# Four tiles of sparse attention in one loop turn, and the division one step earlier

## The chip, the cores and the metric

The kernel runs on one core of a Trainium2 chip. The metric is the device time of one execution in microseconds; the figure for the kernel before is the median of three runs. One further execution was profiled, and every row of the trace comes from it.

## The reference

Two blocks in a row, each an attention plus a mixture of experts. The change lies in the first attention alone. It works on x of 4 batches x 1024 tokens x 256, normalized, and computes two things for every token:

```
scores = einsum('bhqd,bhkd->bhqk', q, k) / sqrt(hd)      # 16 heads of 16
vals, idx = top_k(scores, 16)
sparse = zeros.at[rows, idx].set(vals)                   # all other scores become 0
out = softmax(sparse) @ v ; out @ Wo + bo

scores = einsum('bhsd,btd->bhst', Q, Kc) * scale         # 4 dense heads of 64,
out = softmax(scores) @ Vc                               # one compressed key and value
```

## The kernel before

`attend` handles the attention in **tiles** of 128 query rows: 8 tiles per batch, 32 in all. A tile has 20 **units**, one per head: four blocks of four sparse heads and one dense head. A unit is a 128 x 1024 array of scores.

Each engine runs its own program, written as a software pipeline by `long_ticks` (line 110): a list of pairs (lag, step). In **step** n of the pipeline an engine does each item for unit n - lag, in the order of the list. What an engine does for a unit:

- TensorE: scores (lag 0), turn (6: eight 128 x 128 transposes of the weights into the two PSUM banks `pT`), outputs1 and outputs0 (9 and 8, at the last unit of a block), and at a tile's last unit turn_back (10: six transposes of the tile's output into the same `pT`, L698).
- ScalarE: copy of the scores out of PSUM (0, L718), exponential with its sum (5, L729), copy of the turned weights out of `pT` (6, L740), at a tile's last unit outputs_out (9, L748) and the two store DMAs (13).
- VectorE, for a sparse unit: MAX8 (0, L775), match-replace (0, L799) and, one step later, MAX8 of the rest (1, L807) and the mask of the first 288 columns (1, L786). For a dense unit: a maximum (0, L794) and its negative (1, L783). At a tile's last unit divide (10): wait for turn_back, reciprocal of the sums (L814), two multiplications out of `pT` (L818, L822), which free `pT`.
- GpSimd: the mask of the other 736 columns (0, L847 and L850), after VectorE's L807.
- SP: loads of keys, queries and values, and one zero fill per tile of a later buffer.

Order within an engine is program order; between engines semaphores. A turn needs `pT` free, so behind turn_back TensorE stands until the division is done. Two score buffers in PSUM (`pS`), eight of `sb` and `w` and ten of `wT` bound how far an engine runs ahead; `o`, `sums` and `rsum` have two halves, which alternate by tile.

`long_ticks` unrolls `U` steps, two tiles (40 steps), as one **turn**. A batch has ROUNDS = 4 turns. The code of an engine is: the first turn; an outer loop over three batches that holds an inner loop over turns 1 to 3 (its branch is at line 118) and the next batch's first turn, unrolled (branch at line 130); the inner loop once more for the last batch; and the drain. Counts on semaphores that depend on the turn come from registers (`turns_before`, `pT_uses`, `tile`, `unit`, `sparse_no`).

Of the kernel before, what the change touches and what calls it, by code (L numbers as in the profile page):

```python
# [14 lines left out]
P = 128  # L15
BATCH, SEQ, DIM = 4, 1024, 256
TOK = BATCH * SEQ
TILES = TOK // P
# [5 lines left out]
HEADS0, HD0 = 16, 16  # L24
GROUP = 4
# [7 lines left out]
FF0, FF1 = 256, 512  # L33
NEG = -3.0e38
QT = SEQ // P
ROUNDS = QT // 2
SLOTS_MAX = 72
ROWS = SLOTS_MAX * P
FILL = 11
# [443 lines left out]
def attend(nc, scr, ident, rs2, stacks):  # L483
# [6 lines left out]
    with Stage(nc, "at") as s:  # L490
        s.sems.extend(stacks.kq_in)
        q, k, kq_in = stacks.q, stacks.k, stacks.kq_in
        BLKU = GROUP + 1
        TU = GROUPS * BLKU
        U = 2 * TU
        BU = QT * TU
        WIDE = P // GROUP
        R, RT = 8, 10
# [10 lines left out]
        sums = s.sb("sums", [P, 2, TU])  # L509
        rsum = s.sb("rsum", [P, 2, TU])  # L510
        oT = s.sb("oT", [P, 2, BANK])
        o = [s.sb(f"o{j}", [P, 2, DIM]) for j in range(2)]
        pS = s.ps("pS", [P, 2, SEQ])
# [10 lines left out]
        exped = s.sem("exped")  # L524
# [7 lines left out]
        stored = [s.sem(f"stored{j}") for j in range(2)]  # L532
# [8 lines left out]
        def dense(k):  # L541
            return k % BLKU == GROUP
# [9 lines left out]
        def unit(bi, r, k):  # L552
            return (bi * ROUNDS + r) * U + k

        def tile(bi, r, k):
            return (bi * ROUNDS + r) * 2 + k // TU

        def turns_before(bi, r, k, phase):


            n = (bi * ROUNDS + r) * (U + 2) + k + (k > TU + 3)
            return n if phase == "first" or k > 3 else n - 1

        def pT_uses(bi, r, k, phase):


            return (bi * ROUNDS + r) * (U + 2) + (TU + 4 if k < TU else U + 1 if phase == "drain" else U + 1 + 4)

        def sparse_no(bi, r, k):
            return (bi * ROUNDS + r) * (2 * HEADS0) + k // BLKU * GROUP + k % BLKU  # L570

        def order(k):
            return (k // BLKU * GROUP + k % BLKU) % 2
# [2 lines left out]
        def _(e):  # L576
# [12 lines left out]
            def start(bi, early):  # L589
# [9 lines left out]
                load_q2(bi * QT, 1)  # L599
                e.wait_ge(av, bi * (GR * ROUNDS) + GR)  # L600
                e.sem_inc(passed, 1)
# [18 lines left out]
        @b.tensor  # L620
        def _(e):
            e.sem_inc(scored, TU)
            e.sem_inc(turned, 2 * R)
            e.sem_inc(av, GR)
            e.sem_inc(back, 1)

            def scores(bi, r, u, phase):
                n = unit(bi, r, u)
                blk = u % TU // BLKU
                h = blk * GROUP + u % BLKU  # L630
                if phase in ("first", "open") and u < TU:
                    if u % BLKU == 0:
                        e.wait_ge(kq_in[blk], 16 * 2 * STACKED * (bi + 1))
                    if u == GROUP:
                        e.wait_ge(kc_in, 16 * (bi + 1))
                if dense(u) and blk % 2 == 0:
                    e.wait_ge(q2_in[blk // 2], 16 * (tile(bi, r, u) + 1))
                e.wait_ge(copied, n + 1)
                for c in range(SEQ // BANK):
                    keys = slice(c * BANK, (c + 1) * BANK)  # L640
                    if dense(u):
                        rows = slice(HD1 * (blk % 2), HD1 * (blk % 2) + HD1)
                        m = e.matmul(pS[:, u % 2, keys], q2[rows, blk // 2, :], kc[rows, keys], start=True, stop=True)  # L643
                    else:
                        m = e.matmul(pS[:, u % 2, keys], q[:, h, bass.ds((r * 2 + u // TU) * P, P)], k[:, h, keys],  # L645
                                     start=True, stop=True)
                m.then_inc(scored, 1)

            def turn(bi, r, u, phase):
                n, before = unit(bi, r, u), turns_before(bi, r, u, phase)  # L650
                e.wait_ge(exped, n + 1 + R)
                for j in range(2):
                    e.wait_ge(pT_free[j], before + 1)
                    for c in range(4 * j, 4 * j + 4):
                        m = e.transpose(pT[:, j, (c % 4) * P:(c % 4 + 1) * P], w[:, u % R, c * P:(c + 1) * P], ident[:])  # L655
                    m.then_inc(turned, 1)

            def outputs(bi, r, u, phase, half):
                if u not in closers:
                    return  # L660
                if phase in ("first", "open") and u == closers[0] and half == 0:
                    e.wait_ge(v_in, 32 * (bi + 1))
                    e.wait_ge(pad, 1)
                if u % TU in (GROUP - 1, 2 * BLKU - 1) and half == 0:
                    e.wait_ge(oT_ok, tile(bi, r, u) + 1)
                e.wait_ge(pT_free[half], turns_before(bi, r, u, phase) + 2)
                blk = u % TU // BLKU
                for c in range(half * QT // 2, (half + 1) * QT // 2):
                    for j in range(2 if dense(u) else GROUP):
                        if dense(u):  # L670
                            slot = (u - BLKU * (1 - j)) % RT
                            out = pO[HD1 * j:HD1 * (j + 1), 1, blk // 2 * P:(blk // 2 + 1) * P]
                            vals = vc[:, c, :]
                        else:
                            slot, h = (u - (GROUP - 1) + j) % RT, blk * GROUP + j
                            out = pO[WIDE * j:WIDE * (j + 1), 0, blk * P:(blk + 1) * P]
                            vals = v[:, c, h * HD0:h * HD0 + WIDE]
                        m = e.matmul(out, vals, wT[:, slot, c * P:(c + 1) * P], start=(c == 0), stop=(c == QT - 1),  # L678
                                     skip_group_check=True)
                if half == 1:  # L680
                    m.then_inc(av, 1)

            def outputs0(bi, r, u, phase):
                outputs(bi, r, u, phase, 0)

            def outputs1(bi, r, u, phase):
                outputs(bi, r, u, phase, 1)

            def turn_back(bi, r, u, phase):
                if u % TU != TU - 1:  # L690
                    return
                t = tile(bi, r, u)
                before = pT_uses(bi, r, u, phase)
                e.wait_ge(oT_ok, t + 1 + 1)
                for j in range(2):
                    e.wait_ge(pT_free[j], before + 1)
                    for g in range((GROUPS, 2)[j]):
                        m = e.transpose(pT[:, j, g * P:(g + 1) * P], oT[:, j, g * P:(g + 1) * P], ident[:])  # L698
                m.then_inc(back, 1)

            long_ticks(e, BATCH, ROUNDS, U, [(0, scores), (6, turn), (9, outputs1), (8, outputs0), (10, turn_back)])

        @b.scalar
        def _(e):
# [15 lines left out]
            def exp(bi, r, u, phase):  # L720
                n = unit(bi, r, u)
                e.wait_ge(dmask, n + 1 + R)
                e.wait_ge(pmask, 2 * n + 2 + 2 * R)
                if dense(u):
                    e.wait_ge(turned, 2 * n + 2)
                if u % TU == 0:
                    e.wait_ge(o_ok, tile(bi, r, u) + 1)
                e.sem_inc(passed, 1)
                e.activation(w[:, u % R, :], (sb if dense(u) else w)[:, u % R, :], ACT.Exp,  # L729
                             bias=negm[:, u % R:u % R + 1],  # L730
                             scale=rs2[:, bass.ds(tile(bi, r, u), 1)] if dense(u) else 1.0,
                             accum_out=sums[:, u // TU, u % TU:u % TU + 1]).then_inc(exped, 1)

            def copy_turned(bi, r, u, phase):
                n, g = unit(bi, r, u), (bi * ROUNDS + r) * GR
# [15 lines left out]
            def store(bi, r, u, phase):  # L751
                if u % TU != TU - 1:
                    return
                t = tile(bi, r, u)
                e.wait_ge(o_ok, t + 1 + 2)
                for j in range(2):
                    e.dma_start(scr[f"o{j}"].rearrange("(t p) d -> p t d", p=P)[:, bass.ds(t, 1), :],
                                o[j][:, u // TU].unsqueeze(1)).then_inc(stored[u // TU], 16)

            long_ticks(e, BATCH, ROUNDS, U, [(0, copy), (5, exp), (6, copy_turned), (9, outputs_out), (13, store)])  # L760
            for j in range(2):
                e.wait_ge(stored[j], 32 * (BATCH * ROUNDS + 1))

        @b.vector
        def _(e):
# [43 lines left out]
            def divide(bi, r, u, phase):  # L809
                if u % TU != TU - 1:  # L810
                    return
                t, half = tile(bi, r, u), u // TU
                e.wait_ge(back, t + 1 + 1)
                e.reciprocal(rsum[:, half, :], sums[:, half, :]).then_inc(divided, 1)  # L814
                e.wait_ge(stored[half], 32 * (bi * ROUNDS + r + 1))
                e.wait_ge(divided, t + 1)
                rb = rsum[:, half, :].rearrange("p (b u) -> p b u", u=BLKU)
                e.tensor_tensor(o[0][:, half, :].rearrange("p (b j d) -> p b j d", b=GROUPS, j=GROUP),  # L818
# [8 lines left out]
                    e.wait_ge(pT_free[j], pT_uses(bi, r, u, phase) + 2)  # L827
                e.sem_inc(o_ok, 1)

            long_ticks(e, BATCH, ROUNDS, U, [(0, first_eight), (1, threshold), (0, without), (1, mask), (10, divide)])  # L830

        @b.gpsimd
        def _(e):
# [1278 lines left out]
```

## Time and profile before

| | |
|---|---|
| median of 3 runs | 3738.91 us (3735.26 to 3739.15) |
| the profiled execution | 3736.99 us, its span 3735.2 us |
| mean granted TensorE clock | 0.895 |
| VectorE busy in the span | 2903.6 us (78%) |
| TensorE / ScalarE / GpSimd | 2950.5 / 2403.5 / 2429.0 us |

The page's forty slices of the span, VectorE and the granted clock in tenths:

```profile
DVE  5599999999999999999999999965633355455444
PEclk9888898888989898898888889888999978899999
```

A digit is the busy share of 93.4 us. The attention is the stretch of nines. In the rows below PE is TensorE, PEld its weight load, DVE is VectorE, ACT ScalarE, POOL GpSimd. In a timeline a row gives the start, the duration, the engine, the line, the operation and its operands, and in square brackets how long the engine was idle before it and what ended that. A "q" behind an engine is its sequencer. A wait for several semaphores is put down to the one that came last; an engine named there may have been done long before.

### The profile page before, as it was taken

What the parts mean: (1) busy time and instruction counts of PE and PEld (TensorE: products, weight loads), DVE (VectorE), ACT (ScalarE), POOL (GpSimd) and SP (SyncE); (2) the same over time, 40 slices, a digit from 0 to 9 for tenths busy, and PEclk for the clock granted to TensorE, in tenths of its full rate; (3) what the DMA queues carried; (4) which work ended last, traced back from release to release, by engine and by line L of the source; (5) the groups of instructions that cost most, each with busy time, mean ns of one, the idle gap of its engine ahead of it and who ended that gap; (6) DMA issues with size and microseconds to landing.
All of it is one profiled execution on the core that took longest, in us unless ns stands there. A gap on an engine that the chain in (4) does not pass through costs nothing. (4 is left out here: it accounts for less than half of the span.)

```text
span 3735.2 us, 79330 instructions
## 1 busy us (share of the span) xinstructions
PE 2950.5 (79%) x22624; PEld 2046.3 (55%) x22625; DVE 2903.6 (78%) x5191; ACT 2403.5 (64%) x4110; POOL 2429.0 (65%) x1422
## 2 busy tenths in 40 slices
PE   8778777787777777777777877777989857699899
PEld 5455544554555455445555545456767644588566
DVE  5599999999999999999999999965633355455444
ACT  3288888888888888888888888863434423122111
POOL 3488888888888888888888888864610056800221
PEclk9888898888989898898888889888999978899999
DMA  6910100410010320001231000114522255522332
GB/s 217 220 33 24 38 22 24 85 46 23 24 38 23 67 66 22 22 25 38 47 70 38 21 22 24 38 42 164 175 79 84 85 203 196 171 67 67 127 118 90
DMA packets 233445, 278.80 MB, mean 75 GB/s; under 512 B 29012, under 2 KB 198740, under 8 KB 232788
## 3 DMA queue, kind: packets, MB, share of 16 engines
q1 hardware_dynamic: 202866, 214.31, 19.8%
q0 software_dynamic: 16384, 48.25, 3.8%
q10 hardware_dynamic: 13794, 11.43, 0.9%
q8 instruction: 186, 3.05, 0.4%
q14 instruction: 215, 1.76, 0.2%
HBM read 136.03 MB, written 137.89 MB: 73 GB/s over the span
## 5 line engine op out<-in xcount | busy, mean ns | idle before, releaser
L847 POOL TENSOR_SCALAR at_w<-at_sb,at_m 128x736 f32<-128x736 f32 x512 | 1113.4, 2175 | 287.8 <-DVE at_m L807 224.8
L655 PE MATMUL at_pT<-ident,at_w 128*128 128x128 f32 x5120 | 816.7, 310 | 460.8 <-ACT at_wT L740 305.8
L655 PEld LDWEIGHTS at_pT<-ident,at_w 128*128 128x128 f32 x5120 | 654.3, 158 | 812.1 <-ACT at_wT L740 484.2
L850 POOL TENSOR_TENSOR at_w<-at_w,at_sb 128x736 f32<-128x736 f32 x512 | 896.7, 1751 | 42.7
L718 ACT ACTIVATE at_sb<-at_pS 128x1024 f32<-128x1024 f32 x640 | 677.3, 1059 | 213.8 <-PE at_pS L645 144.9
L740 ACT ACTIVATE at_wT<-at_pT 128x512 f32<-128x512 f32 x1280 | 718.1, 633 | 124.2 <-PE at_pT L655 124.2
L775 DVE MAX8 at_m<-at_sb 128x8 f32<-128x1024 f32 x512 | 624.7, 1220 | 71.1 <-ACT at_sb L718 57.9
L807 DVE MAX8 at_m<-at_cut 128x8 f32<-128x1024 f32 x512 | 620.3, 1211 | 0.0
L799 DVE MATCH_REPLACE8 at_cut<-at_m,at_sb 128x1024 f32<-128x1024 f32 x512 | 618.8, 1209 | 0.0
L729 ACT ACTIVATE at_w<-at_w,at_negm 128x1024 f32<-128x1024 f32 x512 | 606.3, 1184 | 3.5 <-POOLq L842 2.8
L645 PE MATMUL at_pS<-st_k,st_q 96*128 96x512 bf16 x1024 | 350.2, 428 | 33.0 <-issue 26.9
L678 PE MATMUL at_pO<-at_wT,at_v 128*32 128x128 f32 x8192 | 316.1, 302 | 0.0
L1958 POOL DMA_INDIRECT a_got<-scr_ys,py x64 | 60.8, 950 | 350.2 <-POOLq L59 228.6
L786 DVE SCALAR_TENSOR_TENSOR at_w<-at_sb,at_m 128x288 f32<-128x288 f32 x512 | 276.9, 541 | 0.0
L678 PEld LDWEIGHTS at_pO<-at_wT,at_v 128*32 128x32 f32 x8192 | 236.6, 121 | 57.9 <-issue 52.9
L643 PE MATMUL at_pS<-at_kc,at_q 64*128 64x512 f32 x512 | 255.3, 619 | 12.0 <-DMA at_kc<-scr_kcT 12.0
L1511 PE MATMUL e_pH<-w,e_xT 128*128 x864 | 241.6, 415 | 12.9 <-POOL w L1468 6.1
L1732 POOL DMA_INDIRECT p_got<-scr_ys,py x64 | 61.0, 954 | 275.2 <-POOLq L59 251.8
L1511 PEld LDWEIGHTS e_pH<-w,e_xT 128*128 128x128 f32 x864 | 156.2, 191 | 63.4 <-issue 32.7
L1533 PE MATMUL e_pY<-w,e_hT 128*128 x1296 | 189.6, 291 | 0.5 <-issue 0.3
L1533 PEld LDWEIGHTS e_pY<-w,e_hT 128*128 128x128 f32 x1296 | 163.4, 189 | 2.0 <-issue 1.1
L729 ACT ACTIVATE at_w<-at_sb,at_negm,rs 128x1024 f32<-128x1024 f32 x128 | 161.7, 1263 | 0.0
(264 smaller groups left out, 3800.2 us busy)
## 6 DMA issues: line engine op xcount, KB each, us to landing
scr_xs<-at_zero SPq DMA_DIRECT2D x28, 1408.0 KB, 5.9
e_xb<-scr_xs SPq DMA_DIRECT2D x144, 128.0 KB, 2.0
scr_ys<-e_yb SPq DMA_DIRECT2D x144, 128.0 KB, 1.7
st_q<-scr_qP SPq DMA_DIRECT2D x96, 128.0 KB, 4.8
st_k<-scr_kP SPq DMA_DIRECT2D x96, 128.0 KB, 6.8
scr_o<-at_o ACTq DMA_DIRECT2D x64, 128.0 KB, 1.8
rt_o<-scr_o SPq DMA_DIRECT2D x16, 512.0 KB, 4.7
e_raw<-in_e_w POOLq DMA_DIRECT2D x16, 512.0 KB, 4.8
```

The costliest lines, as they stand in the source:

```text
L655: m = e.transpose(pT[:, j, (c % 4) * P:(c % 4 + 1) * P], w[:, u % R, c * P:(c + 1) * P], ident[:])
L678: m = e.matmul(out, vals, wT[:, slot, c * P:(c + 1) * P], start=(c == 0), stop=(c == QT - 1), skip_group_check=True)
L718: e.activation(sb[:, u % R, :], pS[:, u % 2, :], ACT.Copy).then_inc(copied, 1)
L729: e.activation(w[:, u % R, :], (sb if dense(u) else w)[:, u % R, :], ACT.Exp, bias=negm[:, u % R:u % R + 1], scale=rs2[:, bass.ds(tile(bi, ...
L740: e.activation(wT[:, u % RT, j * BANK:(j + 1) * BANK], pT[:, j, :], ACT.Copy).then_inc(pT_free[j], 1)
L775: e.max(m8[:, z, 0:8], sb[:, z, :]).then_inc(dve, 1)
L799: e.match_replace(cut[:, order(u), :], m8[:, z, 0:8], sb[:, z, :], NEG).then_inc(dve, 1)
L807: e.max(m8[:, z, 8:16], cut[:, order(u), :]).then_inc(thr_ok, 1)
L847: e.tensor_scalar(w[:, z, CUT:], sb[:, z, CUT:], m8[:, z, TOPK - 1:TOPK], None, ALU.is_ge).then_inc(pmask, 1)
L850: e.tensor_tensor(w[:, z, CUT:], w[:, z, CUT:], sb[:, z, CUT:], ALU.mult).then_inc(pmask, 1)
L1511: m = e.matmul(pH[j][:], xT[:, j, px, c, :], w1[:, pw, bass.ds(x, 1), c, :].rearrange("p x f -> p (x f)"), start=(i == 0 and c == 0), stop ...
L1533: m = e.matmul(pY[j][:], hT[:, j, ph, f, :], w2[:, pw, bass.ds(x, 1), f, :].rearrange("p x d -> p (x d)"), start=(f == 0 and i == 0), stop ...
```

## The change

A turn holds four tiles instead of two, so U is 80 and ROUNDS is 2: the inner loop has turn 1 alone. The division moves from lag 10 to lag 9: VectorE does it at the end of the step before, ahead of the next step's L807, L794 and L786. All counts are written for AT_ONCE tiles, and the halves alternate by `u // TU % 2`. The pipeline's other lags, the buffers and the loads stay.

```
+AT_ONCE = 4
+ROUNDS = QT // AT_ONCE                      # was QT // 2
-        U = 2 * TU
+        U = AT_ONCE * TU
...
         def turns_before(bi, r, k, phase):
-            n = (bi * ROUNDS + r) * (U + 2) + k + (k > TU + 3)
+            n = (bi * ROUNDS + r) * (U + AT_ONCE) + k + max(k - 4, 0) // TU
...
         def pT_uses(bi, r, k, phase):
-            return (bi * ROUNDS + r) * (U + 2) + (TU + 4 if k < TU else U + 1 if phase == "drain" else U + 1 + 4)
+            n = (bi * ROUNDS + r) * (U + AT_ONCE) + k // TU
+            return n + (U if phase == "drain" else k // TU * TU + TU + 4)
...
-                t, half = tile(bi, r, u), u // TU
+                t, half = tile(bi, r, u), u // TU % 2
                 e.wait_ge(back, t + 1 + 1)
                 e.reciprocal(rsum[:, half, :], sums[:, half, :]).then_inc(divided, 1)
-                e.wait_ge(stored[half], 32 * (bi * ROUNDS + r + 1))
+                e.wait_ge(stored[half], 32 * ((bi * ROUNDS + r) * (AT_ONCE // 2) + u // TU // 2 + 1))
...
-            long_ticks(e, BATCH, ROUNDS, U, [(0, first_eight), (1, threshold), (0, without), (1, mask), (10, divide)])
+            long_ticks(e, BATCH, ROUNDS, U, [(0, first_eight), (1, threshold), (0, without), (1, mask), (9, divide)])
```

## Rows read from the trace of the kernel before

**Rows 1.** Busy time by stretch, the attention: length, busy us (instructions), granted clock, DMA.

```profile
170.00:2510.00 2340.00, 1774.81 (x17080) 1183.71 (x17080) 2236.49 (x3416) 1998.54 (x3261) 2001.56 (x1026) 0.87 0.14 37
```

**Rows 2.** Waits of VectorE, 272.16 to 2490 us: total, times, longest.

```profile
DVE at_m L775 <- ACT at_sb L718: 47.3, 40, 4.0
...
DVE at_m L775 <- issue: 3.3, 1, 3.3
```

**Rows 3.** Busy time by stretch, division to division, no branch taken (PE, PEld, DVE, ACT, POOL).

```profile
491.31:562.98 71.67, 53.94 (x534) 36.21 (x534) 70.00 (x108) 62.48 (x102) 62.58 (x33) 0.90 0.08 27
709.22:780.98 71.76, 57.04 (x534) 37.97 (x534) 70.01 (x108) 62.51 (x103) 62.55 (x33) 0.86 0.40 79
...
2088.02:2159.70 71.68, 57.29 (x534) 38.13 (x534) 70.01 (x109) 62.47 (x103) 62.56 (x33) 0.86 0.08 27
```

**Rows 4.** The same for the eight stretches with a taken inner branch, and their sum.

```profile
415.51:491.31 75.80, 56.06 (x534) 36.84 (x534) 70.09 (x108) 63.28 (x104) 62.55 (x33) 0.86 0.08 26
562.98:637.54 74.56, 54.23 (x534) 35.77 (x534) 70.09 (x109) 62.56 (x102) 62.53 (x33) 0.89 0.08 27
...
sum 596.75, PE 438.58 PEld 290.28 DVE 560.78 ACT 501.85 POOL 500.44; mean PE 54.82 PEld 36.29 DVE 70.10 ACT 62.73 POOL 62.55
```

**Rows 5.** Timeline of VectorE at a taken inner branch.

```profile
451.97 0.64 DVE L786 SCALAR_TENSOR_TENSOR at_w<-at_sb,at_m 128x288 f32<-128x288 f32 x1
456.57 1.23 DVE L775 MAX8 at_m<-at_sb 128x8 f32<-128x1024 f32 x1 [3.96 <-ACT at_sb L718]
```

**Rows 6.** Timeline of VectorE where the inner branch (at 744.87) falls through.

```profile
745.68 0.65 DVE L786 SCALAR_TENSOR_TENSOR at_w<-at_sb,at_m 128x288 f32<-128x288 f32 x1
746.25 1.21 DVE L775 MAX8 at_m<-at_sb 128x8 f32<-128x1024 f32 x1
```

**Rows 7.** The instructions of line 118: duration in ns (least/median/most), first and last start.

```profile
L118 PEldq COMPARE_BRANCH  x12: 83/3562/3842, 446.4 to 2484.2; - x12
...
L118 DVEq COMPARE_BRANCH  x12: 55/63/76, 451.2 to 2488.8; - x12
```

**Rows 8.** Timeline of all engines around the division at 2159.70.

```profile
2156.17 1.03 PE L698 MATMUL at_pT<-ident,at_oT 128*128 128x128 f32 x6 [1.93 <-ACT at_wT L740]
2156.47 0.51 DVE L786 SCALAR_TENSOR_TENSOR at_w<-at_sb,at_m 128x288 f32<-128x288 f32 x1
...
2156.89 1.22 DVE L807 MAX8 at_m<-at_cut 128x8 f32<-128x1024 f32 x1
...
2159.70 0.27 DVE L814 RECIPROCAL at_rsum<-at_sums 128x20 f32<-128x20 f32 x1
...
2160.55 1.97 PE L655 MATMUL at_pT<-ident,at_w 128*128 128x128 f32 x8 [2.49 <-DVE at_o L818]
2161.15 1.23 DVE L775 MAX8 at_m<-at_sb 128x8 f32<-128x1024 f32 x1 [0.32 <-DVE at_o L822]
...
2163.55 1.03 ACT L718 ACTIVATE at_sb<-at_pS 128x1024 f32<-128x1024 f32 x1 [0.39 <-PE at_pS L645]
...
2164.72 1.23 DVE L775 MAX8 at_m<-at_sb 128x8 f32<-128x1024 f32 x1 [0.72 <-ACT at_sb L718]
```

**Rows 9.** Timeline of TensorE, the turn-back of the tile divided at 562.98.

```profile
556.88 0.93 PE L698 MATMUL at_pT<-ident,at_oT 128*128 128x128 f32 x6 [1.93 <-ACT at_wT L740]
```

**Rows 10.** Timeline of TensorE and VectorE in the last tile.

```profile
2504.12 0.87 PE L698 MATMUL at_pT<-ident,at_oT 128*128 128x128 f32 x6 [0.97 <-ACT at_oT L749]
2505.03 0.28 DVE L814 RECIPROCAL at_rsum<-at_sums 128x20 f32<-128x20 f32 x1 [14.60 <-PE at_pT L698]
```

**Rows 11.** Timeline of GpSimd and ScalarE, the mask and the exponential of one unit.

```profile
2136.41 1.75 POOL L850 TENSOR_TENSOR at_w<-at_w,at_sb 128x736 f32<-128x736 f32 x1
...
2141.49 1.30 ACT L729 ACTIVATE at_w<-at_w,at_negm 128x1024 f32<-128x1024 f32 x1
```

More of the change, by code:

```diff
@@ L35 @@
 QT = SEQ // P
-ROUNDS = QT // 2
+AT_ONCE = 4
+ROUNDS = QT // AT_ONCE
 SLOTS_MAX = 72
@@ L555, in tile @@
         def tile(bi, r, k):
-            return (bi * ROUNDS + r) * 2 + k // TU
+            return (bi * ROUNDS + r) * AT_ONCE + k // TU
         def turns_before(bi, r, k, phase):
-            n = (bi * ROUNDS + r) * (U + 2) + k + (k > TU + 3)
+            n = (bi * ROUNDS + r) * (U + AT_ONCE) + k + max(k - 4, 0) // TU
             return n if phase == "first" or k > 3 else n - 1
         def pT_uses(bi, r, k, phase):
-            return (bi * ROUNDS + r) * (U + 2) + (TU + 4 if k < TU else U + 1 if phase == "drain" else U + 1 + 4)
+            n = (bi * ROUNDS + r) * (U + AT_ONCE) + k // TU
+            return n + (U if phase == "drain" else k // TU * TU + TU + 4)
         def sparse_no(bi, r, k):
-            return (bi * ROUNDS + r) * (2 * HEADS0) + k // BLKU * GROUP + k % BLKU
+            return (bi * ROUNDS + r) * (AT_ONCE * HEADS0) + k // BLKU * GROUP + k % BLKU
         def order(k):
@@ L644, in scores @@
                     else:
-                        m = e.matmul(pS[:, u % 2, keys], q[:, h, bass.ds((r * 2 + u // TU) * P, P)], k[:, h, keys],
+                        m = e.matmul(pS[:, u % 2, keys], q[:, h, bass.ds((r * AT_ONCE + u // TU) * P, P)], k[:, h, keys],
                                      start=True, stop=True)
@@ L731, in exp @@
                              scale=rs2[:, bass.ds(tile(bi, r, u), 1)] if dense(u) else 1.0,
-                             accum_out=sums[:, u // TU, u % TU:u % TU + 1]).then_inc(exped, 1)
+                             accum_out=sums[:, u // TU % 2, u % TU:u % TU + 1]).then_inc(exped, 1)
             def copy_turned(bi, r, u, phase):
@@ L757, in store @@
                     e.dma_start(scr[f"o{j}"].rearrange("(t p) d -> p t d", p=P)[:, bass.ds(t, 1), :],
-                                o[j][:, u // TU].unsqueeze(1)).then_inc(stored[u // TU], 16)
+                                o[j][:, u // TU % 2].unsqueeze(1)).then_inc(stored[u // TU % 2], 16)
             long_ticks(e, BATCH, ROUNDS, U, [(0, copy), (5, exp), (6, copy_turned), (9, outputs_out), (13, store)])
             for j in range(2):
-                e.wait_ge(stored[j], 32 * (BATCH * ROUNDS + 1))
+                e.wait_ge(stored[j], 32 * (TILES // 2 + 1))
         @b.vector
```

## The prediction

> **What bounds the kernel now.** The page comes first: its forty slices show VectorE at nine tenths or more from the third slice to the twenty-sixth, and no other engine there above eight. That stretch is the sparse attention, and the change touches nothing else. Its window row gives 2340 us, with VectorE busy 2236 of them, ScalarE 1999, GpSimd 2002 and TensorE 1775 [rows 1]. So the question is not how busy VectorE is but where the last hundred microseconds sit. The waits of VectorE between the first tile's division and the last loop end answer it: 47.3 us in 40 waits of the MAX8 of line 775, which are put down to ScalarE's copy, and one of 3.3 us put down to nothing [rows 2].
>
> The windows from one division to the next (a tile) split these 40. A tile without a taken loop branch lasts 71.67 to 71.76 us, whatever else goes on [rows 3]. Inside it VectorE waits only once for another engine: 0.72 us before the second MAX8 after the division [rows 8]. There are 31 such waits, one behind each division but the last, 31 x 0.72 = 22.4 us. The other nine, 47.3 - 22.4 = 24.9 us, and the one of 3.3 us, stand at the ten taken loop branches: eight of the inner loop (line 118), two of the outer (line 130).
>
> **Part one: four tiles in a turn.** Work per tile stays: 32 tiles of 20 units, the same instructions on each engine, the same loads and stores. Only the branches change. Before, the inner loop runs rounds 1 to 3 in each of four batches and jumps back twice in each: 8 taken branches per engine. After, it runs round 1 alone and jumps back never; the outer loop still jumps back twice. What a taken branch costs VectorE is visible: its last instruction before the jump ends at 451.97 + 0.64 = 452.61, the next MAX8 starts at 456.57 [rows 5]. The label names ScalarE's copy, but that wait is only what the sequencer met first after the jump. Where the same branch falls through, the MAX8 follows with no gap [rows 6]. TensorE shows it on the branch itself, 0.08 us at the least and 3.56 at the median [rows 7].
>
> The price as a whole comes from the tiles. The eight with an inner jump last 596.75 us together [rows 4]; eight that cross from one turn to the next without a jump last 8 x 71.76 = 574.08 [rows 3]. The difference is 22.7 us. VectorE is the bound, so nothing gives that back later, and nothing is hidden behind it: after the removal MAX8 follows directly, as in [rows 6]. The unrolled copies of the body become twice as long, but the engines already run 40 to 80 steps straight through without a gap, so I cost the length at nothing; if that were wrong, the bound is the whole 22.7.
>
> The Trainium skill speaks against this price: "Advanced Engine Details and Errata", section Control Flow Timing, gives a compare-and-branch about 108 ns, by which eight save 0.9 us and the sum would end near 3714. The branch row alone is of that size on VectorE (63 ns), but the idle stretch behind a taken one is not [rows 5, 7]; "Runtime: NRT & Kernel Launch", section Instruction fetch mechanics, says that a taken branch out of the fetched window must wait for a fetch, and the trace agrees with that one.
>
> **Part two: dividing at step nine.** Call the last unit of a tile u. The moved step issues a reciprocal, two multiplications and a semaphore increment on VectorE, no DMA, and it passes no queue of SP or GpSimd. It goes ahead of step u+10, whose unit is dense: L807, L794 and L786 from 2156.89 to 2159.70, 2.81 us [rows 8]. Its own busy time and its 0.32 us wait for its own writes stay.
>
> What goes is the 0.72 us. Its chain: the division frees the two banks pT; TensorE, which stood 2.49 us for them, then turns unit u+5 (2160.55), only then computes the scores of u+12, ScalarE copies them at 2163.55, and the MAX8 of u+12 starts at 2164.72 [rows 8], 5.02 us after the division began. With the division 2.81 us of VectorE's work earlier, VectorE reaches that MAX8 5.02 - 0.72 + 2.81 = 7.11 us after the division began, 2.1 us later than the copy needs. Next in line is VectorE itself, so all 0.72 go.
>
> The price is a wait for the turn-back (L698). Queued behind a waiting division are L807, L794 and L786; GpSimd's mask waits for L807, so lateness passes through one to one. The turn-back ended at 2156.17 + 1.03 = 2157.20 in this tile, one of the late ones; the last instruction of step u+9 hands over at 2156.89, so it would be 0.31 late, and 0.35 with the 0.04 us from its end to the reciprocal in the last tile, where VectorE really waited for it [rows 10]. But that counts from VectorE's position, and the turn-back follows something else. TensorE and ScalarE drive each other in a ring (ScalarE's copy waits for scores, TensorE's transposes for ScalarE) that starts when the division frees pT [rows 8]. GpSimd is ahead of it: the mask that the exponential at 2141.49 needs ended at 2136.41 + 1.75 = 2138.16, 3.33 us before, more than the 2.1 us by which VectorE and GpSimd fall back against the ring [rows 11]. So the ring's length from division to turn-back counts: 2157.20 - 2088.02 = 69.18 us here, and 556.88 + 0.93 - 491.31 = 66.50 in a tile with a higher granted clock (0.90 against 0.86, means over the levels of 1.2 and 2.4 GHz) [rows 3, 9]. After the change VectorE's own tile is 71.68 - 0.72 = 70.96, so the turn-back is there 70.96 - 69.18 - 0.04 = 1.7 us before it is asked for, at the slower clock. I take a wait of 0; the bounds are 0 and 0.35 per tile, and a gain of at most 0.72.
>
> The remaining edits (halves by u // TU % 2, counts on the semaphores) change numbers in instructions that are there anyway, beside VectorE's work of the step: nothing. ScalarE's store at step 13 finds its output earlier. The last tile drains as before, because there the ring alone sets the end.
>
> **Sum.** The profiled execution took 3736.99 us (span 3735.2). 3736.99 - 22.7 - 22.4 = 3691.9, so 3692. The median of the runs is 3738.91, 1.9 above; the runs spread over 3.9, so I leave it at 3692.
>
> **Rivals.**
> - *The turn-back is late at step nine* (it keeps to VectorE's position, not to the last division): 31 x (0.72 - 0.35) = 11.5 instead of 22.4, so 3703; with no gain at all from the move, 3714. For it: 0.31 us late in [rows 8]. Against it: ScalarE and TensorE name each other in their late waits, and GpSimd is 3.33 us ahead.
> - *The stall at the turn is not the jump's*: something else at that place (the copy that the label names) holds VectorE, and it stays: 3736.99 - 22.4 = 3714.6. Against it: the gapless fall-through. That the change does not do what it says belongs here, if the loop of one round still jumped.
> - *Slower: the ring becomes the bound.* The tile right behind a jump has a granted clock of 0.90, the two far from one 0.86 [rows 3]; if evener work without pauses lowers the granted clock further, the ring stretches by 2.68 us for each 0.04. It decides from a ring of 70.9 us on; the gain at the turns is eaten at 71.68 + 22.7/31 - 0.04 = 72.4, 3.2 us over the longest seen here. At 0.80 it is 69.18 + 0.06 x 67 = 73.2 us: 31 x (73.24 - 71.68) - 22.7 = 26 us slower, 3763. Against it: no tile shown is below 0.86, and TensorE's pause at the division only shortens from 3.3 us to about 2.5.
>
> **How the numbers follow.** The forecast has 0.72, with its own range 3686 to 3698 (spread of the runs, and two remaining jumps of 2 to 4 us each). The late turn-back has 0.13, the stall that stays 0.06, the slower ring 0.04, and 0.05 is left for what I do not see, half of it inside no change. The range 3685 to 3714 takes in the first, the second and about half of the third. About 0.2% (7.5 us) is what a measurement of this kernel can tell from no change: faster 0.93, within it 0.03, slower 0.04.
>
> **What would show it.** Right: no taken inner branch; waits of L775 for the copy down from 40 to one or two, all at outer jumps; tiles of 70.9 to 71.1 us; L814 with no idle time before it but in the last tile; the stretch behind the attention unchanged at 1225 us. The first rival shows as idle time of L814 for L698 in most tiles, the second as gaps of 2 to 4 us where a round ends, the third as tiles above 71 us with a clock below 0.86. The prediction is wrong if tiles come out at 71.7 again.

## The result, and the profile after

The changed kernel takes 3685.19 us (median of 4, 3681.67 to 3687.70) against 3738.97; the ratio is 0.9857, 95% interval 0.9845 to 0.9869. Its profiled execution took 3683.12 us, 53.9 less than that of before; 45.1 were forecast. In its rows the lines from 491 on stand two higher (L775 is L777, L786 is L788, L814 is L816), and line 118 is 119, line 130 is 131.

Busy time by stretch, the attention and everything behind it (length, busy us, granted clock, DMA share):

```profile
170.00:2456.00 2286.00, 1765.91 (x17080) 1194.21 (x17080) 2230.62 (x3418) 2001.41 (x3261) 1997.66 (x1024) 0.88 0.15 37
2456.00:3681.30 1225.30, 1032.40 (x4992) 774.78 (x4992) 579.36 (x1558) 353.18 (x755) 369.60 (x356) 0.92 0.38 127
```

The gain lies in the attention. VectorE is busy for 2231 us instead of 2236 [rows 1]: mostly idle time went, and a little busy time.

The waits of VectorE between the first and the last division (total, times, longest):

```profile
DVE at_m L809 <- DVE at_o L824: 9.5, 31, 0.3
DVE at_m L777 <- issue: 3.7, 2, 1.9
DVE at_cut L801 <- issue: 0.5, 2, 0.3
DVE at_negm L800 <- DVE at_m L777: 0.2, 1, 0.2
```

The row of 40 waits for ScalarE's copy [rows 2] is gone. So is any idle time before the reciprocal L816: it is named nowhere. The two waits of 1.8 us are the outer jumps. The own-write wait of 0.3 us has moved with the division, from L775 to L809.

From division to division; the first two without a jump, the third with an outer one:

```profile
1193.01:1263.86 70.85, 54.91 (x534) 36.91 (x534) 69.82 (x108) 62.58 (x102) 62.44 (x33) 0.89 0.39 72
2328.32:2399.07 70.75, 54.38 (x534) 37.30 (x534) 69.79 (x109) 62.48 (x102) 62.43 (x33) 0.89 0.08 26
978.66:1051.44 72.78, 56.12 (x534) 37.20 (x534) 69.90 (x109) 62.84 (x103) 62.43 (x33) 0.88 0.09 28
```

A tile lasts 70.75 to 70.85 us instead of 71.67 to 71.76 [rows 3], 0.92 less, of which 0.2 are busy time (69.8 against 70.0). Two others without a jump last 71.3 and 71.0; in each lies one of the two pauses of 0.3 us before L801 (third row of the waits).

The branch of line 119, formerly 118, now taken by no engine (ns, least/median/most):

```profile
L119 PEldq COMPARE_BRANCH  x4: 74/83/84, 725.5 to 2428.8; - x4
...
L119 DVEq COMPARE_BRANCH  x4: 43/55/59, 732.9 to 2436.5; - x4
```

The timeline around one division of the changed kernel, all engines:

```profile
1258.98 0.93 PE L700 MATMUL at_pT<-ident,at_oT 128*128 128x128 f32 x6 [2.62 <-ACT at_wT L742]
...
1263.86 0.27 DVE L816 RECIPROCAL at_rsum<-at_sums 128x20 f32<-128x20 f32 x1
...
1266.76 2.12 POOL L849 TENSOR_SCALAR at_w<-at_sb,at_m 128x736 f32<-128x736 f32 x1 [0.33 <-PE at_pT L657]
...
1267.59 0.51 DVE L788 SCALAR_TENSOR_TENSOR at_w<-at_sb,at_m 128x288 f32<-128x288 f32 x1
1267.72 1.02 ACT L720 ACTIVATE at_sb<-at_pS 128x1024 f32<-128x1024 f32 x1 [0.39 <-PE at_pS L647]
...
1270.65 0.20 DVE L785 TENSOR_SCALAR at_negm<-at_m,rs 128x1 f32<-128x1 f32 x1
1270.77 1.22 DVE L777 MAX8 at_m<-at_sb 128x8 f32<-128x1024 f32 x1
```

The turn-back ends at 1259.91, 3.95 us before it is asked for; over all tiles but the last it is 1.65 to 4.25 us early, where 1.7 was forecast for the slower clock. The copy of unit u+12 ends at 1268.74, 2.0 us before its MAX8 at 1270.77, which follows L785 with no gap. Of the 0.92 us, 0.72 are the wait. 0.08 are the end of the instruction in front of it: L785 shows 0.20 us, but with a successor at hand that one starts after 0.12. And 0.13 are L788 at 1267.59: 0.51 us, where a dense step's mask otherwise takes 0.64, as the next dense step of this kernel still shows:

```profile
1284.83 0.64 DVE L788 SCALAR_TENSOR_TENSOR at_w<-at_sb,at_m 128x288 f32<-128x288 f32 x1
1285.14 2.32 POOL L849 TENSOR_SCALAR at_w<-at_sb,at_m 128x736 f32<-128x736 f32 x1
```

Here GpSimd starts its mask 0.3 us after VectorE and both take longer (2.32 against 2.12). Behind the division it had started 0.8 us before VectorE: there VectorE's mask runs wholly inside GpSimd's instruction, and neither takes longer.

### The profile page after: what moved, and what is told of

It is laid out like the page before. It is cut to its first block and busy times, and to the rows that moved or that the text cites. A ratio compares the mean times of both kernels' runs of the same rounds, so it can differ in the third digit from the quotient of the medians.

```text
span 3681.3 us, 77265 instructions
## 1 busy us (share of the span) xinstructions
PE 2942.8 (80%) x22624; PEld 2056.4 (56%) x22625; DVE 2895.8 (79%) x5191; ACT 2406.6 (65%) x4110; POOL 2424.5 (66%) x1422
## 5 line engine op out<-in xcount | busy, mean ns | idle before, releaser
L777 DVE MAX8 at_m<-at_sb 128x8 f32<-128x1024 f32 x512 | 624.1, 1219 | 14.3 <-ACT at_sb L720 10.6
L809 DVE MAX8 at_m<-at_cut 128x8 f32<-128x1024 f32 x512 | 620.7, 1212 | 9.5 <-DVE at_o L824 9.5
L801 DVE MATCH_REPLACE8 at_cut<-at_m,at_sb 128x1024 f32<-128x1024 f32 x512 | 618.9, 1209 | 0.5 <-issue 0.5
L731 ACT ACTIVATE at_w<-at_w,at_negm 128x1024 f32<-128x1024 f32 x512 | 605.0, 1182 | 12.0 <-POOLq L844 7.5
L647 PE MATMUL at_pS<-st_k,st_q 96*128 96x512 bf16 x1024 | 340.4, 417 | 11.2 <-ACTq L707 5.7
L788 DVE SCALAR_TENSOR_TENSOR at_w<-at_sb,at_m 128x288 f32<-128x288 f32 x512 | 274.4, 536 | 0.0
L680 PEld LDWEIGHTS at_pO<-at_wT,at_v 128*32 128x32 f32 x8192 | 240.4, 123 | 60.8 <-issue 54.8
L731 ACT ACTIVATE at_w<-at_sb,at_negm,rs 128x1024 f32<-128x1024 f32 x128 | 162.2, 1267 | 0.0
```

Source lines behind the costliest of these rows:

```text
L777: e.max(m8[:, z, 0:8], sb[:, z, :]).then_inc(dve, 1)
L801: e.match_replace(cut[:, order(u), :], m8[:, z, 0:8], sb[:, z, :], NEG).then_inc(dve, 1)
L809: e.max(m8[:, z, 8:16], cut[:, order(u), :]).then_inc(thr_ok, 1)
```

## Experiments

**Each part alone.** The first keeps four tiles in a turn and puts the division back, the second keeps two tiles and moves the division.

```
-long_ticks(..., (9, divide)])     # the changed kernel
+long_ticks(..., (10, divide)])
```

> Four tiles in a turn, the division back at step ten. If the two parts add up: the eight inner jumps go (22.7 us), the 31 waits of 0.72 us stay, tiles without a jump stay at 71.7 us, about 3739 - 23 = 3716 us. Rival (the two parts depend on each other, or the longer body does more than drop jumps): well below 3710, or tiles other than 71.7 us.

3714.34 us, ratio 0.9940 (0.9923 to 0.9957): 24.0 us for eight jumps (16 to 29 by the interval), 3.0 each. The waits of VectorE are otherwise nearly the old ones, 28 of 0.72 us, two of 1.1 and two outer jumps of 3.1 and 2.7 us:

```profile
DVE at_m L777 <- ACT at_sb L720: 22.2, 30, 1.1
DVE at_m L777 <- DVE at_o L824: 9.3, 30, 0.3
DVE at_m L777 <- issue: 5.8, 2, 3.1
```

```
-long_ticks(..., (10, divide)])    # the kernel before
+long_ticks(..., (9, divide)])
```

> Two tiles in a turn as before, the division at step nine. If a move by one step saves only its wait: 31 x 0.72 = 22.4 us, about 3717 us. If it also saves the unhidden end of the instruction before the wait (0.08 us) and one slow L786 per tile (0.12 us): 31 x 0.92 = 28.5 us, 3710 us. If in addition a jump is dear because its code fetch stands behind the zero fill that SP issues 3.5 to 5 us before it, and TensorE and SP run 2 us further ahead with step nine: the ten jumps fall from 2.8 us to about 1.9 each, 3701 us.

3697.27 us, ratio 0.9899 (0.9880 to 0.9917). That is 41 us, near the third expectation and far from the first, so the two parts do not add up: 24.0 + 41.0 = 65 against 53.9. The traces say it with less scatter: the last division comes 22.3 us earlier than before in the first experiment, 37.2 in the second and 51.2 in the changed kernel, 8.3 less than the sum. What they share are the jumps. All ten now cost 1.7 to 2.1 us:

```profile
DVE at_m L775 <- issue: 17.6, 10, 2.1
DVE at_m L807 <- DVE at_o L822: 9.5, 30, 0.3
```

28.2 us before, 17.6 now: moving the division also made the jumps cheaper by 10.6 us. Of these, 8.2 lie at the eight inner jumps, which the changed kernel does not have: that is what the sum counts twice.

**Why a jump has several prices.** In the trace of before SP issues the zero fill (1.4 MB) at 447.66 and VectorE jumps at 451.16:

```profile
447.66 1.19 SPq L610 DMA_DIRECT2D scr_xs<-at_zero  x1
451.65 1.02 ACT L718 ACTIVATE at_sb<-at_pS 128x1024 f32<-128x1024 f32 x1 [1.46 <-PE at_pS L645]
```

The second row is the copy that the MAX8 at 456.57 is said to wait for [rows 5]; it ended at 452.67. With the fill 3.5 us ahead of the jump VectorE's sequencer next shows an instruction 5.0 us after it; with the fill 6.1 us ahead (1010.06 and 1016.20 in the changed kernel) 2.8 us after it. To test this alone, the kernel before issues the fill ten units earlier:

```
             load_q2(bi * QT + t, 0)
+            e.dma_start(scr["xs"][...], zero[...]).then_inc(zeroed, 16)
             load_q2(bi * QT + t, 1)
-            e.dma_start(scr["xs"][...], zero[...]).then_inc(zeroed, 16)
```

> The kernel before, SP issuing the zero fill of a tile ten units earlier, between its two query loads, so that no fill is in flight at a loop jump. If the code fetch after a jump stands behind the fill (VectorE's sequencer resumes 5.0 us after a jump with the fill 3.5 us ahead of it, 2.8 us with 6.4 us): all ten jumps cost VectorE about 1.8 us instead of 2.1 to 4.0 (28.2 in all), about 10 us less, 3728 us. Rival (the jump's price hangs on the code's place or on step ten itself): the ten gaps stay at 2.1 to 4.0 us and the time at 3738.

3726.05 us, ratio 0.9965 (0.9953 to 0.9977). The jump of [rows 5], now with no fill under way:

```profile
452.03 0.63 DVE L786 SCALAR_TENSOR_TENSOR at_w<-at_sb,at_m 128x288 f32<-128x288 f32 x1
454.37 1.23 DVE L775 MAX8 at_m<-at_sb 128x8 f32<-128x1024 f32 x1 [1.71 <-issue]
```

1.71 us instead of 3.96, with division, tiles and code in their old order. All ten gaps lie between 1.6 and 2.1, 18.0 us in all. So the price of a jump is about 1.8 us, and up to 2.2 more where the fill is in flight. The label is "issue" at this jump and four more, still ScalarE's copy at the other five; the copy was never the cause, for in the trace of before it ended 3.1 to 4.1 us ahead of the MAX8 at each of the ten jumps.

The DMA queues show what the fill does. What they moved in the first 1.5 us behind this jump (451.25 to 452.80: queue, kind, packets, MB, share), in the kernel before and then with the fill earlier:

```profile
q1 hardware_dynamic: 527, 0.54, 104.5%
```

```profile
q14 instruction: 1, 0.01, 2.0%
```

Before, there are 527 packets of the fill and none of the kind instruction, the code. The first of code goes 2.7 us behind the jump, when the fill's last are done (2.9). With the fill earlier a packet of code goes 1.0 us behind this jump and 1.0 to 1.3 us behind the other nine. Which engine a packet of code is for the trace does not say.

**Two other steps for the division**, in the changed kernel.

```
-long_ticks(..., (9, divide)])
+long_ticks(..., (11, divide)])    # e4; e3: (8, divide)
```

> Four tiles in a turn, the division at step eleven. If the chain division, free pT, turn, scores, copy, MAX8 (5.0 us) sets the wait: the next MAX8 comes 1.4 us after the division, so VectorE waits 3.6 us in each of 31 tiles instead of 0.72 us at step ten, 31 x 2.9 = 91 us above the kernel with step ten, about 3807 us. Rival (the 0.72 us belong to that MAX8 and not to the division): no more than 3720 us.

3803.42 us, ratio 1.0183 (1.0164 to 1.0202). The chain from the division to the second MAX8 behind it is as long as ever, 5.03 us, and VectorE waits in it:

```profile
872.30 0.27 DVE L816 RECIPROCAL at_rsum<-at_sums 128x20 f32<-128x20 f32 x1
...
877.33 1.23 DVE L777 MAX8 at_m<-at_sb 128x8 f32<-128x1024 f32 x1 [3.89 <-ACT at_sb L720]
```

The wait is 3.89 instead of the expected 3.6 because the 0.32 us for its own writes now lie inside it.

> Four tiles in a turn, the division at step eight. If the turn-back follows the last division (the ring of TensorE and ScalarE): its length of 67 to 69 us is still below VectorE's 70.8 us, so VectorE waits for nothing and the time stays at 3685 us within 5. Rival (the turn-back keeps its place among VectorE's steps): the division, 3.9 us earlier, finds it 0 to 2.3 us late, about 0.5 us on average over the tiles, 3701 us.

3708.51 us, ratio 0.9920 (0.9901 to 0.9939): 23 us slower than step nine, against my theory and beyond the rival. Its waits, VectorE's and then ScalarE's:

```profile
DVE at_rsum L816 <- PE at_pT L700: 15.2, 27, 0.7
```

```profile
ACT at_w L731 <- POOLq L844: 80.0, 86, 1.0
ACT at_w L731 <- POOL at_w L852: 40.6, 55, 0.8
```

The same rows at step nine:

```profile
ACT at_w L731 <- POOLq L844: 7.2, 12, 1.0
ACT at_w L731 <- POOL at_w L852: 1.2, 3, 0.8
```

At step eight ScalarE's exponentials stand for GpSimd's masks again and again. GpSimd follows VectorE's L809, so the ring of TensorE and ScalarE no longer counts from the division but is tied to VectorE's steps: from a division to the end of the next turn-back it takes 71.5 to 71.7 us in most tiles, as long as VectorE's tile, and 66.8 to 69.4 at step nine. The turn-back is then 0.56 us late in most tiles; and all four dense masks of a tile take 0.64 us again, for the division no longer stands ahead of one. Together with the 0.08 us that is the 0.8 us by which its tiles (71.63 to 71.70) exceed 70.84. To test the tie, GpSimd gets less to do at step eight:

```
-e.tensor_tensor(w[:, z, CUT:], w[:, z, CUT:], sb[:, z, CUT:], ALU.mult)
+e.tensor_tensor(w[:, z, HALF:], w[:, z, HALF:], sb[:, z, HALF:], ALU.mult)   # 368 of 736 columns
```

> Four tiles in a turn, division at step eight, and GpSimd's second instruction of a mask leaves out half of its columns (368 of 736 keep the bare mask, not masked scores), about 0.85 us less per unit. If step eight waits because ScalarE's exponentials stand for GpSimd's masks, which ties the turn-back to VectorE's steps: the 0.56 us before L816 (the reciprocal) and ScalarE's waits for GpSimd go, tiles fall from 71.6 to 70.8 us or less, about 3684 us. Rival (the ring ties itself to VectorE in another way, or is too long for step eight by itself): L816 still waits 0.3 us or more per tile, 3700 us or above.

3692.76 us, ratio 0.9883 (0.9862 to 0.9903). The wait before the reciprocal is gone from the list:

```profile
DVE at_m L778 <- DVE at_o L825: 8.4, 27, 0.3
DVE at_m L778 <- issue: 3.4, 2, 1.7
DVE at_o L821 <- DVE at_rsum L817: 1.4, 3, 0.5
```

ScalarE's waits for GpSimd, which were expected to go too, have not (L732 is L731 above):

```profile
ACT at_w L732 <- POOL at_w L853: 90.9, 152, 2.1
```

So half of the expectation failed. With GpSimd's second instruction at 0.97 us instead of 1.75 the turn-back comes 0.8 to 2.2 us ahead of the division instead of behind it: that GpSimd's masks set its lateness is shown. The ring is not free of them; from division to turn-back it still takes 69.3 to 70.4 us, and a turn-back that no mask holds was not tried at step eight. The tiles last 71.2 us and not 70.8. What is left is the mask of the dense step, now 0.70 us four times a tile:

```profile
1288.48 2.12 POOL L850 TENSOR_SCALAR at_w<-at_sb,at_m 128x736 f32<-128x736 f32 x1
1288.95 0.70 DVE L789 SCALAR_TENSOR_TENSOR at_w<-at_sb,at_m 128x288 f32<-128x288 f32 x1
```

4 x 0.19 instead of 3 x 0.13 above 0.51 make 0.37 us of the 0.39. The offsets seen (0.3 us after VectorE's start, 0.5 before it, 0.7 to 1.0 before it) go with 0.64, 0.70 and 0.51 us. That the masks disturb each other when they start within half a microsecond is what this suggests; it was not tried by itself.

**No jumps at all.** All loops of the attention written out, but SP's.

```
-        with e.Fori(1, rounds) as r:
+        for r in range(1, rounds):
...
-    with e.Fori(0, outer - 1) as b:
+    for b in range(outer - 1):
```

> The changed kernel with both loops of the attention written out for all engines but SP, no jump left. If straight code of any length is free: the two outer jumps (1.84 and 1.86 us, with 0.1 around each) go, 3681 us, and every tile lasts 70.7 to 70.9 us. Rival (code of four times the length meets a fetch that stalls): gaps of 1 us or more on VectorE inside tiles, 3690 us or above.

3686.46 us, ratio 0.9864 (0.9849 to 0.9879): no gain over the changed kernel that can be measured. The gaps at the jumps are gone, and something behind the attention took the gain back:

```profile
170.00:2452.30 2282.30, 1729.33 (x17080) 1183.60 (x17080) 2230.57 (x3419) 2001.71 (x3261) 1997.12 (x1024) 0.89 0.15 37
2452.30:3682.50 1230.20, 1041.00 (x4992) 781.68 (x4992) 579.61 (x1558) 353.13 (x755) 369.61 (x356) 0.91 0.38 126
```

The attention ends 3.7 us earlier, the rest lasts 4.9 longer. Much of this is the scatter of the profiled executions: from the last division to the end, nine traces of kernels with jumps take 1226.4 to 1230.8 us (1227.5 in the changed kernel). This one takes 1232.5 and the other one without jumps, below, 1235.7, both more than all nine. Why is open. Within the attention eight tiles last 71.0 to 71.3 us, not the 70.7 to 70.9 expected, where the changed kernel has two such tiles without a jump; no gap of 1 us stands in any.

**A version that beats both.** Four times a tile VectorE idles 0.15 us between a MAX8 and the instruction that needs its result. The dense unit's negative maximum can stand there.

```
-[(0, first_eight), (1, threshold), (0, without), (1, mask), (9, divide)]
+[(0, first_eight), (1, threshold), (1, mask_dense), (0, without), (1, mask_sparse), (9, divide)]
```

> The changed kernel, the negative maximum of a dense unit (L783 of the kernel before, 0.12 us) put between the MAX8 of the next unit and the instruction that waits for it. If the 0.15 us that VectorE idles there, four times a tile, is bare latency that an independent instruction fills: 128 x 0.12 to 0.15 = 15 to 19 us less, 3668 us. Rival (VectorE is not the bound to that depth, the turn-back or the copy is late next): L814 or the MAX8 of line 775 wait instead, 3680 us or above.

3666.94 us, ratio 0.9812 (0.9798 to 0.9825), 18 us below the changed kernel:

```profile
1261.18 1.22 DVE L777 MAX8 at_m<-at_sb 128x8 f32<-128x1024 f32 x1
1262.32 0.20 DVE L785 TENSOR_SCALAR at_negm<-at_m,rs 128x1 f32<-128x1 f32 x1
1262.55 0.15 DVE L808 TENSOR_SCALAR at_negm<-at_m 128x1 f32<-128x1 f32 x1
```

L785 lies where the gap was, and L808 starts 1.37 us after the MAX8 as it did without it (1.36 in the changed kernel). Nothing else comes late: L824, the reciprocal there, waits nowhere but in the last tile. With both loops written out as well:

> The last two together: no jumps, and the dense unit's negative maximum first. If both hold they add up, 3685 - 4 - 17 = 3664 us. Rival: with tiles of 70.3 us the ring of TensorE and ScalarE (67 to 69 us) or GpSimd's masks come late, and L814 waits in some tiles, 3670 us or above.

3666.28 us, ratio 0.9804 (0.9790 to 0.9817): the same as without. Its last division comes 3.6 us earlier, the rest lasts 5.3 longer, as above and as open.

## Why the prediction was right, and where its sizes were off

- *The eight inner jumps, 22.7 us.* Right: 24.0 by themselves, the branch falls through, the tile that crosses it is as long as the others. The rival by which the stall stays (3714.6) is out. The length of the unrolled code, "at nothing", cost about half a microsecond: two pauses of 0.3 us on VectorE, which each trace with four tiles in a turn and its jumps has and none with two tiles. The Trainium skill's 108 ns for a compare-and-branch ("Advanced Engine Details and Errata", Control Flow Timing) has the size of the branch row alone (63 ns on VectorE [rows 7]); the sum of 0.9 us worked out from it is refuted.
- *The two outer jumps, "the outer loop still jumps back twice" at no change.* Mis-sized: 3.33 and 2.89 us became 1.84 and 1.86, 2.5 us less. The prediction took the price of a jump as the jump's own. TensorE and ScalarE run further ahead with step nine, SP's fill follows TensorE's scores, and so the fill is issued 6.1 and 6.4 us ahead of these jumps instead of 4.6 and 4.3; its last packets are done 0.0 and 0.1 us behind them instead of 1.9 and 2.3. For the same reason the 22.7 us belong to the first part only as long as the second is not there: with step nine alone the eight inner jumps cost 13.8 us, before 22.0.
- *The wait of 0.72 us per tile, and "its own busy time stays".* The wait went as forecast, in all 31 tiles; the chain of 5.02 us and the slack of 2.1 us (2.0 measured) were right. The term was too small by 0.2 us a tile, 6 us in all: the 0.08 us hidden end, and the 0.13 us of one dense mask, which changed its place against GpSimd's. The first is read from the rows, the second goes with the place in every trace but was not tried alone.
- *No wait for the turn-back, because the ring counts from the division.* Right at step nine: it is early in each tile but the last, and the ring from a division to the end of the next turn-back is as long as it was, 66.8 to 69.4 us against 66.0 to 69.3 before (69.18 in the prediction). But the margin against GpSimd was read from one row. GpSimd's 3.33 us less 2.1 left 1.2, and the ring meets GpSimd's masks in some tiles already (15 waits, 8.4 us, hidden). One step further and the tie holds.
- *Sum.* 22.7 + 31 x 0.92 + 2.5 = 53.7 against 53.9 between the two profiled executions. That is closer than the terms deserve: the last tile's drain, 51.8 us before and 54.8 after, gives back what the earlier division took there, and the stretch behind the attention was 2.9 us shorter, for which no step of the change gives a reason and which lies within the scatter of the traces. The measured 3685.19 lies just below the 3686 to 3698 that the prediction gave its own case, and at the very edge of its whole range from 3685: the mechanism was right, the saving too small by the two terms above.
- *The slower rival* did not come near: the granted clock is 0.88 in both kernels where the stretch ends with the attention (170 to 2507 us before, 170 to 2456 after; [rows 1], which runs to 2510, has 0.87).

## What to carry to other kernels

A wait with a label at a loop's end need not be that label's: look whether the branch was taken and when the sequencer goes on. Where an engine is the bound, moving an item of it past independent work is worth the wait behind it, until a third engine, which follows the bound one, ties the answer to its steps; step nine had 0.7 us to win, step eight lost 0.8. Two parts of a change that meet at the same place (here jumps and the fill) do not add up, so time each of them alone.

## What was not expected of the hardware

- A taken branch cost VectorE 1.6 to 2.1 us of idle time with no large DMA under way, and 2.1 to 4.0 us where a write of 1.4 MB had been issued 3.5 to 5 us before it. Moving that write away, with nothing else changed, made ten jumps cheaper by 10 us in all. At the dearest jump no packet of code moved for 2.7 us, until the write was through; without the write one moved after 1.0.
- A VectorE mask of 128x288 took 0.51, 0.64 or 0.70 us by when GpSimd's mask of the same buffer had started (0.7 to 1.0 us before, 0.3 after, 0.5 before), and GpSimd's 2.12 became 2.33 in the second case alone.
